# Target attention over 2048 histories: one PE loop over all steps but the last, normalising on ScalarE, and the combined weights of all batches made in the prologue

**Profiler page.** The page is one execution under the profiler, slowest core; times in us unless marked ns, Lnnn a source line. Parts: engine busy times, 40 slices in busy tenths (PEclk is TensorE's granted clock), DMA queues, the critical chain, the costliest instruction groups (busy, mean ns, idle before and its releaser), DMA issues.

```text
span 592.1 us, 41650 instructions
## 1 busy us (share of the span) xinstructions
PE 542.7 (92%) x18666; PEld 438.5 (74%) x18666; DVE 522.1 (88%) x577; ACT 263.3 (44%) x885; POOL 307.1 (52%) x1125
## 2 busy tenths in 40 slices
PE   5677799999999999999999999999999999999976
PEld 4465678787787877778787787877778787787755
DVE  4747689999999999999999999999999999999950
ACT  2223355445444554455445444553455345544523
POOL 6644445473745638364473745538364563836300
PEclk9879999999999999999999999999999999999999
DMA  8977699999999999999999999999999999999910
GB/s 329 412 272 245 240 403 401 403 397 408 396 402 404 406 394 397 399 404 399 402 402 404 397 392 413 403 395 392 408 399 403 401 404 398 397 405 405 396 73 7
DMA packets 47694, 219.17 MB, mean 370 GB/s; under 512 B 5696, under 2 KB 14416, under 8 KB 47648
## 3 DMA queue, kind: packets, MB, share of 16 engines
q1 hardware_dynamic: 46368, 217.35, 93.3%
q0 software_dynamic: 704, 1.05, 0.5%
q10 hardware_dynamic: 576, 0.25, 0.2%
HBM read 217.58 MB, written 1.05 MB: 369 GB/s over the span
## 4 chain that ended last, share of the span: by engine, by line
PE 72%; ACT 8%; DMA 8%; issue 6%; DVE 5%; SPq 0%; ACTq 0%; POOLq 0%; POOL 0%; DVEq 0%
PE ps_c L278 27%; PE ps_s L247 24%; PE ps_p L261 10%; ACT p_pad L385 8%; DMA hist<-r_history_sequence 7%; PE ps_y L288 4%; PE ps_u L235 3%; PE ps_u L295 3%; DVE blocks L447 3%; DMA w_in<-L_rec_W_o 1%; PE ps_p L337 1%; DVE probs_t L471 1%; DVE weights L467 1%; SPq L151 0%; DVE inv_sum L465 0%
## 5 line engine op out<-in xcount | busy, mean ns | idle before, releaser
L447 DVE STREAM_TRANSPOSE blocks<-hist 128x1536 f32<-128x1536 f32 (+1 forms) x256 | 457.6, 1818 | 13.0 <-DMA hist<-r_history_sequence 12.1
L196 POOL COPY u_pad<-u_sb 32x32 f32<-32x32 f32 x1024 | 234.4, 229 | 193.0 <-ACT u_sb L371 135.1
L278 PE MATMUL ps_c<-hist,p_pad 64*32 64x128 f32 x12800 | 203.2, 272 | 11.8 <-issue 11.0
L247 PE MATMUL ps_s<-blocks,u_pad 128*32 128x200 f32 x4096 | 194.0, 336 | 17.6 <-ACT p_pad L385 8.4
L278 PEld LDWEIGHTS ps_c<-hist,p_pad 64*32 64x32 f32 x12800 | 183.4, 106 | 34.5 <-issue 33.3
L385 ACT ACTIVATE p_pad<-ps_p,own 128x200 f32<-128x200 f32 x512 | 170.1, 443 | 44.3 <-PE ps_p L261 44.3
L247 PEld LDWEIGHTS ps_s<-blocks,u_pad 128*32 128x32 f32 x4096 | 123.6, 110 | 71.1 <-DVE blocks L447 21.2
L394 ACT COPY ctx_sb<-ps_c 128x128 f32<-128x128 f32 x128 | 27.8, 269 | 138.6 <-PE ps_c L278 138.6
L200 POOL TENSOR_SCALAR bias<-mask 128x200 f32<-128x200 int32 x64 | 56.5, 882 | 58.7 <-DVE neg_max L456 43.5
L376 ACT ACTIVATE probs<-neg_score,neg_max 128x200 f32<-128x200 f32 x64 | 29.6, 462 | 121.0 <-DVE neg_max L456 121.0
L261 PE MATMUL ps_p<-probs_t,place_sel 128*64 128x112 f32 x1024 | 64.7, 269 | 8.5 <-DVE probs_t L471 6.0
(11 more groups left out here) (37 smaller groups left out, 84.1 us busy)
## 6 DMA issues: line engine op xcount, KB each, us to landing
hist<-r_history_sequence SPq DMA_DIRECT2D x128, 832.0 KB, 8.5
hist<-r_history_sequence SPq DMA_DIRECT2D x128, 768.0 KB, 5.9
mask<-r_mask SPq DMA_DIRECT2D x64, 100.0 KB, 6.2
out<-out_sb POOLq DMA_DIRECT2D x21, 48.0 KB, 4.8
x_t<-r_target_item SPq DMA_DIRECT2D x1, 976.0 KB, 17.2
w_in<-L_rec_W_k ACTq DMA_DIRECT2D x1, 64.0 KB, 2.0
w_in<-L_rec_W_q SPq DMA_DIRECT2D x1, 64.0 KB, 2.3
w_in<-L_rec_W_v ACTq DMA_DIRECT2D x1, 64.0 KB, 6.7
```

What stands on the lines that cost most here:

```text
L196: pool.tensor_copy(to, source[Q * c:Q * c + Q, a]).then_inc(u_pad_ready, 1)
L247: mm = pe.matmul(ps_s[ring][Q * b:Q * b + Q, 0:S].rearrange("p (t j) -> p t j", j=J), u_pad[ring][:, i, b, c, :], blocks[slot][:, :, c, J ...
L278: mm = pe.matmul(ps_c[alpha][at:at + Q, 0:D], p_pad[rows, t + par, i, :], hist[2 * ring + i][rows, t + par, :], start=(t == 0), stop=(t + ...
L447: dve.transpose(blocks[g % BLOCKS][:, t0:t1].rearrange("p t c k -> p (t c k)"), hist[g % SLOTS][:, t0:t1, :].rearrange("p t d -> p (t d)") ...
```

**Old kernel.**

| what | value |
|---|---|
| time, median of 3 runs | 593.98 us (592.8 to 595.83) |
| the profiled execution: its own time / its span | 593.87 us / 592.1 us |
| busy: PE, PE weight loads, VectorE, ScalarE, GpSimd | 542.7, 438.5, 522.1, 263.3, 307.1 us |
| granted PE clock, mean | 0.99 |
| history and mask loaded in a step | 2 x 832 KB + 2 x 768 KB + 100 KB |
| DMA share and rate, 30 to 40 us | 0.79, 264 GB/s |
| DMA share and rate, 40 to 80 us | 0.75, 271 GB/s |
| DMA share and rate, 80 to 120 us | 1.02, 402 GB/s |
| DMA share and rate, 560 us to the end | 0.17, 69 GB/s |
| VectorE waiting for history, all stretches together | 12.1 us |
| the DMA queue of SyncE waiting for the contexts | 373.0 us, 65 times |

**Computes.**

```python
q = (target_item @ W_q).reshape(b, H, HD)            # b=2048, H=4, HD=32, D=128
k = (history_sequence @ W_k).reshape(b, S, H, HD)    # S=200
v = (history_sequence @ W_v).reshape(b, S, H, HD)
scores = jnp.einsum('bhd,bshd->bhs', q, k) / SCALE
scores = jnp.where(mask[:, None, :] == 0, NEG, scores)
attn = jax.nn.softmax(scores, axis=-1)
out = jnp.einsum('bhs,bshd->bhd', attn, v).reshape(b, A)
return out @ W_o
```

**Patch.** PE's loop now covers steps 0 to 62 in 21 rounds, and only the last step stands behind it. In it a step is woven differently: the turn of the context stands behind both halves of the scores in every third step, and its waits count differently. `u` of all 2048 batches is computed in the prologue: for the first 128 batches from a small load, and for the rest in four chunks of up to 512 columns, two ahead of the scores of step 0 and two behind them; the targets for it (960 KB) are the second load of SyncE's queue, ahead of all history, where they stood behind the history of two steps. The multiplication by 1/sum goes from VectorE to ScalarE, and VectorE takes the reciprocal in the middle of a transpose that is cut in two. The 51 small products on PE ahead of the first scores are taken out. The mask of the next step is loaded behind all four history transfers instead of behind the second. The last 32 batches get an output tile of their own.

```diff
     INV_SCALE = float(HD) ** -0.5
-    LOOPS = (NP - 1) // RING - 1
-    IDLE = 51
-    WARM = 12
-    assert D == P and GROUP * J == P and S == T * J and NP == RING * (LOOPS + 1) + 1
+    LOOPS = (NP - 1) // RING
+    IDLE = 0
+    WARM = 3
+    CHUNKS = ((0, P), (P, 640), (640, 1152), (1152, 1664), (1664, B))
+    assert D == P and GROUP * J == P and S == T * J and NP == RING * LOOPS + 1
 
...
         out_sb = sb("out_sb", [ROUND, D])
-        x_t = sb("x_t", [P, NR * ROUND])
-        u_sb = [sb(f"u_sb{n}", [P, H, ROUND]) for n in range(2)]
+        last_sb = sb("last_sb", [Q, D])
+        x_t = sb("x_t", [P, B])
+        u_sb = sb("u_sb", [P, H, B])
         w_in = sb("w_in", [P, 4, P])
...
         rest_loaded = sem("rest_loaded")
-        x_zero = sem("x_zero")
         hist_loaded = [[sem(f"hist_loaded{n}_{h}") for h in range(2)] for n in range(SLOTS)]
...
         @block.sync
         def _(sp):
             sp.dma_start(w_in[:, 0, :], w_q_t).then_inc(qk_loaded, 16)
+            sp.dma_start(x_t[:, P:B], target_t[:, P:B]).then_inc(rest_loaded, 16)
 
             def load_mask(p):
...
                         load_mask(0)
-                    if i == 1 and h == 0 and p + 1 < NP:
-                        load_mask(p + 1)
-                if p == 1:
-                    sp.dma_start(x_t[:, ROUND:B], target_t[:, ROUND:B]).then_inc(rest_loaded, 16)
+                if p + 1 < NP:
+                    load_mask(p + 1)
             sp.wait_ge(out_stored, 16 * NR)
...
         @block.gpsimd
...
 
+            pool.memset(ctx_sb[:, :, :], 0.0).then_inc(ctx_copied, 2)
             pool.memset(ctx_t[:, :, :], 0.0).then_inc(ctx_t_copied, 1)
-            pool.memset(x_t[:, B:NR * ROUND], 0.0).then_inc(x_zero, 1)
             pool.wait_ge(ident_ready, 1)
...
             def spread(p):
 
-                pool.wait_ge(u_copied, p // RING + 1)
+                pool.wait_ge(u_copied, 1 if p < 4 else 1 + H * (1 + (p - 4) // 16))
                 wait(pool, scores_done, 2 * (p - RING) + 2)
-                at = (p % RING) * PAIR
-                source = u_sb[(p // RING) % 2][:, :, at:at + PAIR].rearrange("p h (i a b) -> p a i b h", i=2, a=A)
+                source = u_sb[:, :, p * PAIR:(p + 1) * PAIR].rearrange("p h (i a b) -> p a i b h", i=2, a=A)
                 for k in range(4):
...
                     pool.dma_start(out[r * ROUND:(r + 1) * ROUND, :], out_sb[:, :]).then_inc(out_stored, 16)
-            for r in range(NR - 2, NR):
-                pool.wait_ge(y_copied, r + 1)
-                pool.dma_start(out[r * ROUND:r * ROUND + rows_of(r), :],
-                               out_sb[0:rows_of(r), :]).then_inc(out_stored, 16)
+            pool.wait_ge(y_copied, NR - 1)
+            pool.dma_start(out[(NR - 2) * ROUND:(NR - 1) * ROUND, :], out_sb[:, :]).then_inc(out_stored, 16)
+            pool.wait_ge(y_copied, NR)
+            pool.dma_start(out[(NR - 1) * ROUND:B, :], last_sb[:, :]).then_inc(out_stored, 16)
 
         @block.tensor
         def _(pe):
-            def combine(r):
-                wait(pe, u_copied, r)
-                at = r * ROUND
+            def combine(k):
+                n0, n1 = CHUNKS[k]
                 for h in range(H):
-                    mm = pe.matmul(ps_u[:, h * ROUND:(h + 1) * ROUND], w_qk[:, h, :],
-                                   x_t[:, bass.ds(at, ROUND)] if not isinstance(r, int) else x_t[:, at:at + ROUND],
-                                   start=True, stop=True)
-                mm.then_inc(u_done, 1)
+                    n = H * (k - 1) + h
+                    wait(pe, u_copied, n)
+                    pe.matmul((ps_u, ps_y)[n % 2][:, 0:n1 - n0], w_qk[:, h, :], x_t[:, n0:n1],
+                              start=True, stop=True).then_inc(u_done, 1)
 
             def scores(p, ring, i):
-                pe.wait_ge(turned, 4 * p + i + 3)
+                pe.wait_ge(turned, 5 * p + i + 4)
                 if i == 0:
...
             def place(q):
...
                 pe.wait_ge(probs_turned, q + 1)
-                wait(pe, expanded, q)
                 for x in range(4):
...
 
-            def step(q, ring, r, first=False):
+            def step(q, ring, r):
+                after = (ring + 1) % RING
                 place(q)
-                if not first:
-                    pe.wait_ge(ctx_copied, 2 * q)
+                if ring < 2:
+                    pe.wait_ge(ctx_copied, 2 * q + 2)
                     turn_context()
-                    if ring == 0:
-                        combine(r + 1)
                     if ring == 1:
                         outputs(q - 1)
-                scores(q + 1, (ring + 1) % RING, 0)
-                pe.wait_ge(expanded, q + 1)
-                scores(q + 1, (ring + 1) % RING, 1)
+                    scores(q + 1, after, 0)
+                    pe.wait_ge(expanded, q + 1)
+                    scores(q + 1, after, 1)
+                else:
+                    scores(q + 1, after, 0)
+                    scores(q + 1, after, 1)
+                    pe.wait_ge(expanded, q + 1)
+                    pe.wait_ge(ctx_copied, 2 * q + 2)
+                    turn_context()
                 context(ring, 0)
                 context(ring, 1)
-                if first:
-                    pe.wait_ge(rest_loaded, 16)
-                    pe.wait_ge(x_zero, 1)
-                    combine(1)
 
...
             pe.wait_ge(x_loaded, 16)
-            combine(0)
+            for h in range(H):
+                mm = pe.matmul(ps_u[:, h * P:(h + 1) * P], w_qk[:, h, :], x_t[:, 0:P], start=True, stop=True)
+            mm.then_inc(u_done, 1)
             pe.wait_ge(vo_loaded, 32)
...
                 pe.matmul(ps_p[0:Q, 0:Q], ident[:, 0:Q], ident[:, 0:Q], start=True, stop=True)
+            pe.wait_ge(rest_loaded, 16)
+            combine(1)
+            combine(2)
             scores(0, 0, 0)
             scores(0, 0, 1)
-            step(0, 0, 0, first=True)
+            combine(3)
+            combine(4)
+            pe.wait_ge(u_copied, 1 + 4 * H)
             with pe.Fori(0, LOOPS) as r:
+                step(3 * r, 0, r)
                 step(3 * r + 1, 1, r)
                 step(3 * r + 2, 2, r)
-                step(3 * r + 3, 0, r + 1)
-            step(NP - 3, 1, NR - 2)
-            step(NP - 2, 2, NR - 2)
 
             place(NP - 1)
-            pe.wait_ge(ctx_copied, 2 * (NP - 1))
+            pe.wait_ge(ctx_copied, 2 * NP)
             turn_context()
-            for _ in range(WARM):
+            pe.wait_ge(ctx_t_copied, NP - 1)
+            for _ in range(4 * WARM):
                 pe.transpose(ps_s[1][:, 0:P], ident[:, :], ident[:, :])
...
             context(0, 0)
+            context(0, 1)
             outputs(NP - 1)
-            context(0, 1)
-            pe.wait_ge(ctx_copied, 2 * NP)
+            pe.wait_ge(ctx_copied, 2 * NP + 2)
             turn_context()
-            outputs(NP)
+            pe.wait_ge(ctx_t_copied, NP + 1)
+            for h in range(H):
+                mm = pe.matmul(ps_p[0:Q, 0:D], ctx_t[:, h, 0:Q], w_vo[:, h, :], start=(h == 0), stop=(h == H - 1))
+            mm.then_inc(y_done, 1)
 
         @block.scalar
         def _(act):
             act.dma_start(w_in[:, 1, :], w_k_t).then_inc(qk_loaded, 16)
-            act.dma_start(x_t[:, 0:ROUND], target_t[:, 0:ROUND]).then_inc(x_loaded, 16)
+            act.dma_start(x_t[:, 0:P], target_t[:, 0:P]).then_inc(x_loaded, 16)
             for n, w in ((2, w_v_t), (3, w_o)):
...
 
-            def copy_combined(r):
-                act.wait_ge(u_done, r + 1)
-                wait(act, u_pad_ready, 16 * RING * (r - 1))
-                act.copy(u_sb[r % 2][:, :, :], ps_u[:, 0:H * ROUND].rearrange("p (h n) -> p h n", h=H)).then_inc(u_copied, 1)
+            def copy_combined(k):
+                n0, n1 = CHUNKS[k]
+                for h in range(H):
+                    n = H * (k - 1) + h
+                    act.wait_ge(u_done, n + 2)
+                    act.copy(u_sb[:, h, n0:n1], (ps_u, ps_y)[n % 2][:, 0:n1 - n0]).then_inc(u_copied, 1)
 
             def exponent(p):
                 act.wait_ge(max_ready, p + 1)
-                wait(act, weighted, p - 1)
                 act.activation(probs[p % 2][:, :], neg_score[p % 2][:, :], ACT.Exp, bias=neg_max[:, 0:1],
                                scale=-1.0, accum_out=row_sum[p % 2][:, 0:1]).then_inc(exp_done, 1)
+            def normalise(p):
+                act.wait_ge(inv_ready, p + 1)
+                if p == 0:
+                    act.wait_ge(weights_zero, 1)
+                wait(act, probs_turned, p)
+                act.activation(weights[:, 0:S], probs[p % 2][:, :], ACT.Copy,
+                               scale=inv_sum[:, 0:1]).then_inc(weighted, 1)
 
             def expand(p):
...
             def finish(p):
                 act.wait_ge(ctx_done, 2 * p + 2)
-                wait(act, ctx_t_done, p)
+                act.wait_ge(ctx_t_done, p + 1)
                 for alpha in range(2):
...
```

(41 more changed lines are left out.)

**Effect.** The kernel now needs 0.7% less time.

| | before | after |
|---|---|---|
| time, median of 20 runs each | 592.55 us (590.41 to 596.43) | 587.85 us (584.55 to 593.04) |
| ratio after / before | | 0.993, 95% interval 0.9909 to 0.9951 |
| span of the profiled execution | 592.1 us | 585.7 us |
| busy: PE / VectorE / ScalarE | 542.7 / 522.1 / 263.3 us | 531.5 / 503.9 / 293.1 us |

The account below looks back on a forecast made before the run. PE, VectorE and the DMA engines ran side by side at their limits; after the change the transfers would bound a step. The terms: 594 - 14 + 7 - 2 - 2 - 3 = 580 us, between 570 and 593.

Parts of the forecast that it names:

- the steady steps: Some 57 steps between 80 and 560 us: each about 0.25 us shorter without combines and normalising, minus 14 us.
- The bound of the transfers: With less engine work the DMA transfers limit a step: 8.14 us at 415 GB/s, 8.2 us expected.
- Step 0 comes 7 us later: At the start: the combine in the prologue, estimated at 15 us of PE work, delays the first step, plus 7 us.
- a combine that stood behind a whole context: At the start: step 1 no longer waits for this combine, minus 2 us.
- the pauses of an unrolled step: At the start: one unrolled PE step in front is gone, with its pauses without visible cause, minus 2 us.
- The pauses of unrolled code behind the loop go: Near the end: two unrolled PE steps behind the loop are gone, with their pauses, minus 3 us.
- The way to the other side: DMA gives only 400 GB/s, steps stay 8.4 us, start delay felt fully, pauses move: about 598 us; slower by over 0.5%: 0.13.

**Why the forecast had the right side and the wrong size.**

The forecast was 580 us, 14 us less. Measured were 587.85 against 592.55 us: a ratio of 0.993 (0.9909 to 0.9951), a gain of 4.7 us, a third of what was forecast. The time lies inside the range of 570 to 593 us and the direction was right, but the largest term of the sum, the steady steps, came out at a quarter, and with it the forecast's account of what bounds a step failed.

**The cause of the small gain.** PE's busy time fell by 11 us and VectorE's by 18 us, but the steady step only from 8.483 to 8.413 us. Taking the combine out of the loop gained next to nothing there. It stood between the turn of the context and the scores, in a step in which PE must wait before the second half of its scores for ScalarE to expand the placed probabilities into `p_pad` (eight instructions, 2.7 us). With the combine's products put back into that place of the changed kernel, the rounds of three steps that ran without a pause took 25.09 to 25.10 us, not longer than the 25.09 to 25.15 us of most rounds without them: 1.0 us of products had become a wait of 0.75 us on `p_pad`. (With the normalising on VectorE it may have cost a little: that step took 8.52 us before the change, and 8.41 us with the combine out and the normalising back on VectorE.) And the same work now stands in the prologue, where it is not free: cutting its products to 32 columns shortened the span by 5.5 us.

A second part of the loss lies in the third step of a round, in which the change put the turn of the context behind the scores. It took 8.42 us before and takes 8.44 us now, though VectorE's multiplication is gone; with the multiplication back on VectorE it took 8.78 us, since PE then stood idle for 1.04 us ahead of and between its scores, waiting for VectorE's transposed blocks, where it had been idle for 0.68 us in that step before. So what the normalising gave in this step, the new order had most likely taken. The traces show the waits; the order was not changed by itself.

**Step by step.**

- *With the combines and the normalising gone the engines could do a step in 8.1 us, so that it falls by 0.25 us to the bound of the transfers: minus 14 us.* This is the step that failed; it measured minus 3.4 us over 56 steps. The busy time taken off an engine was counted as time taken off the step. The engines' chain of waits held a step at 8.37 us, not at 8.1. The normalising alone counted, and mainly in one step of three: with it put back on VectorE, PE's wait for the transposed blocks in that step was 0.88 instead of 0.52 us, the steady step 8.535 us, and the kernel took 595.4 us, 0.4% more than before the change. So without this part there is no gain at all.
- *The bound of the transfers.* Half right. The forecast took the transfers for the only bound once the engines had less work. With 12% fewer bytes per step the kernel still took 585.7 us and 8.37 us a step, so the engines' chain alone holds the step there. With half of the score products and a part of the transposes left out instead, the step was 8.20 us at first and 8.36 us on average, and VectorE waited 60 us in 400 for history: the transfers lie right behind. Two bounds within 0.2 us of each other let neither be won by relieving one.
- *Step 0 comes 7 us later.* Right: the first maximum stood at 25.23 instead of 18.25 us, and the combine's products took some 17 us on PE where 15 were estimated. Of this 2.8 us were left at step 6, where the forecast left 3 us (plus 7, minus 2 for a combine that stood behind a whole context, minus 2 for the pauses of an unrolled step). How they were regained was only partly named. The pauses without a releaser came to 8.6 us in the first 80 us before (2.44, 1.72, 2.17 and 2.29 us) and to 5.7 us now (1.23, 1.93 and 2.49 us, all in the loop's first round), so that 3 us went where the forecast had 2. And from the placing of step 0 to that of step 1 PE took 8.9 us where it had taken 16.6 us: besides the pause and the combine, the clock had a part in it, which the forecast did not name. Behind the long products the granted clock was 1.00 between 20 and 40 us where it had been 0.83 and 0.72, and placing the probabilities took 0.99 us and not 1.76 us.
- *The pauses of unrolled code behind the loop go: minus 3 us.* Right in kind, and the end gave more than forecast: 5.8 us, from step 62 on. The trace before has 3.5 us of pauses there (0.39, 2.00, 0.79 and 0.33 us), the trace after none over 0.3 us. With three steps unrolled again behind the loop and nothing else changed, pauses of 3.08 and 0.84 us came back and the kernel took 595.1 us, a ratio to the kernel before of 1.0023 where the change has 0.993. What of the 5.8 us lies beyond the pauses, in the new order of the last contexts and outputs, was not measured by itself.
- *The way to the other side:* that beside busy engines the DMA engines give no more than 400 GB/s. They gave 406 GB/s in the changed kernel and up to 415 GB/s with less work beside them. The steady steps stayed at 8.4 us as this way had it, but for another reason: they stayed there with 12% fewer bytes too.

Put together, each by one part undone: the normalising on ScalarE gives 1.1% or 6.6 us (1.0042 against 0.993), the loop up to the last step 0.9% or 5.5 us, the combine in the prologue takes 5.5 us (by the spans) to 8.6 us (by the ratios) back, and its leaving the loop gives next to nothing. These parts add up to 3.5 to 6.6 us where 4.7 us were measured; the intervals are too wide, and the new order of PE's steps too entangled with them, to say more.

**What to carry to other kernels.**

Before the busy time of an instruction is counted as a gain, look at the same engine's next wait: where it ends on another engine within the same stretch, work taken out ahead of it only makes the wait longer, and moved to a stretch without such a wait it costs time. Price it in the round in which it stands, not by its sum over the kernel, and compare the round step by step: a gain in one step can pay for a loss that the same change made there. A busy share near 1 of the DMA engines is no bound until fewer bytes make the step shorter, and a bound that is relieved needs a look at the next one beside it. Code that PE ran for the first time had a price in pauses here, 3.9 us for three unrolled steps; it is worth a look whether such steps can be rounds of the loop.

**What the runs showed of the hardware that was not expected.**

- Four products more in the body of PE's loop (16 instructions with their weight loads) took the kernel from 587.9 to 702.8 us, with pauses of up to 7.7 us every few rounds and 54 instead of 9 instruction packets on one queue. The loop of the kernel before also had four such products, with 17 packets and without those pauses; what makes the difference was not tried and stays open.
- With 12% fewer bytes the DMA engines' share of busy time went only from 1.02 to 0.95.
- The clock of the scores of step 0 changed with what ran ahead of them: with the prologue's products cut to 32 columns they took 5.56 us at the lower level, and 2.91 us behind products of 512 columns. It is not the width alone: in the kernel before, behind 51 products of 32 columns that all had the same weights, the granted clock was 1.00 between 10 and 20 us and 61 of their 64 instructions took 2.87 us.
